# Second attention of a macaron transformer block: where its constants are made, on which engine its last norm and its key split run, and where its last rows are sent

## The chip, the cores and the metric

The kernel runs on one core of a Trainium2 chip. The metric is device time in microseconds of one execution; three runs of the kernel before gave 1813.74 us at the median, from 1812.65 to 1818.33.

## The reference

The input is 8 sequences of 512 tokens with 128 channels (4096 tokens). Six layers follow one another, each on a layer norm of its input and each added back to it: a feed-forward layer, an attention with 16 heads of width 64, the same feed-forward layer, a mixture of experts, a second attention, and the same mixture of experts again. The parts that matter here:

```python
def _L1_attn_ref(x, W_kqv, b_kqv, W_proj, b_proj, slopes):   # x: 8 x 512 x 128, H = 16, D = 8
    k, q, v = jnp.split(x @ W_kqv + b_kqv, 3, axis=-1)
    attn = jnp.einsum('bqhd,bkhd->bhqk', q, k) * (1.0 / jnp.sqrt(jnp.float32(D)))
    bias = slopes[:, None, None] * jnp.tril(rel)              # rel = j - i
    bias = jnp.where(j > i, NEG_INF, bias)
    attn = jax.nn.softmax(attn + bias[None], axis=-1)
    y = jnp.einsum('bhqk,bkhd->bqhd', attn, v).reshape(b, s, e)
    return y @ W_proj + b_proj

def _L1_ffn_ref(x, Wg, bg, W1, W2, W3):                       # E = 8 experts, TOPK = 2, hidden 512
    top_v, top_i = jax.lax.top_k(xt @ Wg + bg, TOPK)
    # a token's place in its expert is its rank in token order; beyond the capacity of 640 it is dropped
    h = jax.nn.silu(jnp.einsum('ecd,edh->ech', disp, W1)) * jnp.einsum('ecd,edh->ech', disp, W2)
    out = jnp.einsum('ech,ehd->ecd', h, W3)
    y = (softmax(top_v)[:, :, None] * sel).sum(axis=1)

x = x + 0.5 * _L1_ffn_ref(_layernorm(x), ...)
x = x + _L1_attn_ref(_layernorm(x), ...)
x = x + 0.5 * _L1_ffn_ref(_layernorm(x), ...)
```

## The kernel before

The residual `x` stays in SBUF for the whole kernel. Each layer is one or two blocks; in a block every engine has its own list of instructions, in an order written out by hand, and waits on semaphores that others raise. Between two blocks the semaphores of the finished part are cleared and all engines meet at a barrier. Products that need float32 accuracy are made from a high and a low part (`Wh`, `Wl`, `XTh`, `XTl`), three matmuls for one.

**First expert layer** (`moe("m1")`). `route` gives each token its two experts and places; GpSimd sends each group of 128 rows with two indirect DMAs into the DRAM buffer `slots`. Its last 16 sends stand at the start of the block of `experts` (the argument `last`), beside SP's loads of the first two experts' weights (L2267 to L2271). SP then waits for all sends and loads the first expert's rows (L2262). An expert e on each engine: TensorE multiplies the eight units of `W1` and `W2` (L2307 to L2309), turns the next expert's rows (L2294) and multiplies by `W3` (L2318); ScalarE and VectorE make the products `hid` (L2384), then the high and low parts of the next rows and weights (L2376, L2372). VectorE then waits for the down products, scales them (`result`, L2404), and GpSimd adds them to the tokens in DRAM with five indirect DMAs (L2250). The tokens summed this way are in `summed`.

**Second attention** (`narrow_attention`). A first block makes its constants: SP loads batch 0 of `x` (L1124), then nine small constants, then the other batches. VectorE clears `Vp` (L1145), takes the statistics of batch 0, makes the high and low parts of the key and query weights with each head's columns repeated (L1159, L1162), and the table `bias` of slope times distance, one multiplication for each of 16 heads (L1173). GpSimd makes the distances and the router's constants, and masks the table's last 128 columns (L1186). TensorE makes the row that is added to every token (L1140, L1176).

A second block does the work, in 32 steps (`QUADS`), four a batch, each with four heads. In step n:

- `project(n + 1, i)` makes keys (i = 0) and queries (i = 1) for the next step in the bank `pm`. For each of the two, ScalarE makes `Z`, the part of every second head (`low`, L1498), and VectorE subtracts it to get the rest (`stack`, L1597), so that `st` holds what the scores (L1311) contract over 32 rows. As both go through `pm`, the queries are projected when VectorE has stacked the keys.
- VectorE adds the bias to the scores and finds the maxima (L1608), ScalarE takes the exponentials (L1504), TensorE turns the probabilities of step n - 1 (`turn`, L1332) through two banks, ScalarE and VectorE copy them to `PT`, six each (L1511, L1617), and TensorE multiplies them by the values (`mix`, L1339). `back` turns the result of step n - 2, which VectorE divides (L1623, L1625) into `O`.
- Around this stand, by the step's number in its batch, work of the batch before (`forth`, `out_project`, `add`), the norm and input of the batch after (`rows_in`, `turn_in`, `take_in`, `split`), and the routing of the second expert layer for batches one and two back: the second norm (`rows`), the turned rows, logits, choice, `count`, `ranks`, `address`, and eight sends (`send`). GpSimd does these in one list per batch: count, rows in, addresses, split, sends, rows.

A norm here (`row_norm`) is: statistics on VectorE, then on GpSimd a power (L1743), four small operations of one Newton step (L1745 to L1751), and four normalisations of 128x128 (L1756). After the last step, GpSimd handles batch 6 (count, addresses, eight sends) and then batch 7 (norm, count, addresses, eight sends), and with that the block ends. `experts("m2")` follows, with no sends in its block.

## Time and profile before

| | |
|---|---|
| median of three runs | 1813.74 us |
| profiled execution | 1813.21 us, span 1811.5 us |
| TensorE busy | 1479.8 us (82%) |
| VectorE busy | 1219.0 us (67%) |
| ScalarE busy | 1053.5 us (58%) |
| GpSimd busy | 798.8 us (44%) |
| mean granted clock of TensorE | 0.912 of full speed |

Busy times are of one profiled execution. A matmul's end is modelled, so a busy TensorE can still hold small gaps. In the rows below, times are microseconds from the start of the span; PE is TensorE, PEld its weight loads, DVE VectorE, ACT ScalarE, POOL GpSimd and SP the engine that issues most DMAs. L with a number is a line of the kernel, which can be that of a helper shared by several callers. A name such as `a1`, `m1` or `m2` ahead of a tile tells the layer: second attention, first and second expert layer.

### The profile page before, as it was taken

How to read it: one execution, taken by the hardware profiler on the slowest of the kernel's cores; microseconds unless marked ns; L12 is line 12 of the kernel's file. 1: busy time of each engine (PE TensorE's matmuls, PEld its weight loads, DVE VectorE, ACT ScalarE, POOL GpSimd, SP SyncE). 2: the span in 40 equal slices, each digit the busy share in tenths (PEclk: the TensorE clock that was granted, in tenths of full speed). 3: DMA queues.
4: the chain of work that ended last, by engine and by line, in shares of the span. 5: the costliest groups of instructions: out<-in, count | busy, mean ns of one | idle time of the engine just before them, and what ended most of it. 6: DMA issues, size and time to landing. Idle time of an engine off the chain costs nothing. (4 is left out here: it accounts for less than half of the span.)

```text
span 1811.5 us, 31998 instructions
## 1 busy us (share of the span) xinstructions
PE 1479.8 (82%) x10778; PEld 1105.7 (61%) x10778; DVE 1219.0 (67%) x4792; ACT 1053.5 (58%) x2531; POOL 798.8 (44%) x1119
## 2 busy tenths in 40 slices
PE   6879999999999999969330992599999999970695
PEld 5656767676767667648220992366666666640695
DVE  6747777768777777755660554598989989960352
ACT  5667766767676767613110440498888888850341
POOL 3435554555454554510275453302533454235165
PEclk9979999999999999979655996599999999995798
DMA  3900000000000000000112443000000000000462
GB/s 114 228 1 1 1 1 1 1 1 1 1 1 1 1 1 1 2 14 1 54 42 59 110 83 69 1 2 7 19 5 16 19 14 11 2 16 4 108 122 30
DMA packets 75825, 52.88 MB, mean 29 GB/s; under 512 B 6600, under 2 KB 69834, under 8 KB 75664
## 3 DMA queue, kind: packets, MB, share of 16 engines
q1 hardware_dynamic: 59360, 40.03, 7.9%
q0 software_dynamic: 15616, 10.23, 4.0%
q8 instruction: 86, 1.41, 0.3%
q14 instruction: 75, 0.61, 0.1%
q10 hardware_dynamic: 688, 0.59, 0.1%
HBM read 28.25 MB, written 26.26 MB: 30 GB/s over the span
## 5 line engine op out<-in xcount | busy, mean ns | idle before, releaser
L818 POOL TENSOR_TENSOR a0prob<-a0prob,a0inv 128x512 f32<-128x512 f32 (+3 forms) x512 | 349.8, 720 | 325.1 <-DVE a0inv L1024 325.1
L968 ACT ACTIVATE a0prob<-a0prob,a0nm 128x512 f32<-128x512 f32 (+3 forms) x512 | 281.7, 553 | 35.2 <-DVE a0nm L1017 35.1
L1504 ACT ACTIVATE a1prob<-a1prob,a1nm 128x384 f32<-128x384 f32 (+3 forms) x512 | 252.3, 554 | 6.0 <-DVE a1nm L1608 4.7
L1608 DVE CUSTOM_DVE_ANT_0 a1prob<-a1ps,a1bias 128x256 f32<-128x256 f32 (+3 forms) x512 | 228.8, 484 | 15.1 <-issue 14.9
L1017 DVE CUSTOM_DVE_ANT_0 a0prob<-a0ps,a0bias 128x512 f32<-128x512 f32 (+3 forms) x512 | 231.2, 482 | 1.2 <-issue 1.2
L1332 PE MATMUL a1pt<-ident,a1prob 128*128 128x128 f32 x1280 | 192.3, 282 | 20.5 <-DVE a1PT L1617 19.0
L862 PE MATMUL a0pt<-ident,a0prob 128*128 128x128 f32 x1280 | 181.6, 281 | 5.2 <-POOL a0prob L818 4.5
L1332 PEld LDWEIGHTS a1pt<-ident,a1prob 128*128 128x128 f32 x1280 | 144.3, 143 | 57.7 <-DVE a1PT L1617 35.4
L862 PEld LDWEIGHTS a0pt<-ident,a0prob 128*128 128x128 f32 x1280 | 141.7, 142 | 48.9 <-POOL a0prob L818 18.2
L870 PE MATMUL a0pm<-a0PT,a0V 128*64 128x512 f32 (+3 forms) x1024 | 157.7, 444 | 0.0
L1030 DVE COPY a0PT<-a0pt 128x256 f32<-128x256 f32 (+1 forms) x256 | 136.8, 554 | 16.8 <-PE a0pt L862 16.8
L1617 DVE COPY a1PT<-a1pt 128x512 f32<-128x512 f32 (+1 forms) x192 | 114.7, 597 | 11.1 <-PE a1pt L1332 10.6
L973 ACT ACTIVATE a0PT<-a0pt 128x512 f32<-128x512 f32 x128 | 75.0, 586 | 77.1 <-PE a0pt L862 77.1
L870 PEld LDWEIGHTS a0pm<-a0PT,a0V 128*64 128x64 f32 x1024 | 65.0, 137 | 86.9 <-issue 45.7
L1511 ACT ACTIVATE a1PT<-a1pt 128x512 f32<-128x512 f32 x192 | 95.2, 522 | 38.7 <-PE a1pt L1332 35.8
L968 ACT ACTIVATION_READ_ACCUMULATOR a0prob<-a0prob,a0nm 128x1 f32 x512 | 97.6, 191 | 0.0
L840 PE MATMUL a0ps<-a0Kh,a0Qh 64*128 64x512 f32 (+3 forms) x512 | 96.8, 375 | 0.7 <-DVE a0nm L1017 0.7
L2250 POOL DMA_INDIRECT out_y<-m2res,m2token x40 | 61.7, 1544 | 70.5 <-DVE m2res L2404 52.6
L958 ACT ACTIVATE a0Qh<-a0pm 128x512 fp32r<-128x512 f32 x64 | 38.3, 599 | 87.0 <-PE a0pm L831 86.9
L2250 POOL DMA_INDIRECT summed<-m1res,m1token x40 | 61.7, 1543 | 59.0 <-DVE m1res L2404 45.0
L1339 PE MATMUL a1pm<-a1PT,a1Vp 128*32 128x512 f32 (+3 forms) x1024 | 83.1, 439 | 1.1 <-DVE a1PT L1617 1.1
L840 PE MATMUL a0ps<-a0Kh,a0Ql 64*128 64x512 f32 (+3 forms) x512 | 83.2, 322 | 0.0
(394 smaller groups left out, 3450.1 us busy)
## 6 DMA issues: line engine op xcount, KB each, us to landing
m1w<-in_W SPq DMA_DIRECT2D x24, 256.0 KB, 3.6
m2w<-in_W SPq DMA_DIRECT2D x24, 256.0 KB, 3.6
slots<-blank SPq DMA_DIRECT2D x16, 330.0 KB, 7.0
m1in<-slots SPq DMA_DIRECT2D x8, 330.0 KB, 3.4
m2in<-slots SPq DMA_DIRECT2D x8, 330.0 KB, 3.5
skew<-a0rows SPq DMA_DIRECT2D x1, 2056.0 KB, 8.9
a0bias<-skew SPq DMA_DIRECT2D x1, 2048.0 KB, 8.4
summed<-x SPq DMA_DIRECT2D x1, 2048.0 KB, 8.9
```

The costliest lines, as they stand in the source:

```text
L818: c = nc.gpsimd.tensor_tensor(s, s, inv[n % 2][a][:, i:i + 1].broadcast_to([P, (i + 1) * P]), ALU.mult)
L840: s = nc.tensor.matmul(bank[:, at:at + w], x_[p][r, q], y_[p][r, 0:w], start=(j == 0), stop=(j == 2))
L862: t = nc.tensor.transpose(pt[bank][:, o:o + P], prob[n % 2][a][:, at:at + P], ident[:])
L870: m = nc.tensor.matmul(po[a * d:(a + 1) * d, j * P:S], V[:, j, (h + a) * d:(h + a + 1) * d], PT[a][:, KEYS[j]:KEYS[j] + S - j * P], start= ...
L968: nc.scalar.activation(s, s, ACT.Exp, bias=negmax[n % 2][a][:, i:i + 1], scale=-1.0, accum_out=total[n % 2][a][:, i:i + 1]).then_inc(exp_o ...
L1017: nc.vector.tensor_tensor_reduce(out=prob[n % 2][a][:, START[i]:START[i] + w], in0=bank[:, at:at + w], in1=bias[:, n % PAIRS * 2 + a, S - ...
L1030: nc.vector.tensor_copy(PT[a][:, KEYS[j]:KEYS[j] + w], pt[k % 2][:, 0:w]).then_inc(td_ok, 1)
L1332: t = nc.tensor.transpose(bank[:, o:o + P], prob[n % 2][a][:, at:at + P], ident[:])
L1504: nc.scalar.activation(s, s, ACT.Exp, bias=negmax[n % 2][a][:, i:i + 1], scale=-1.0).then_inc(exp_ok, 1)
L1608: nc.vector.tensor_tensor_reduce(out=prob[n % 2][a][:, START[i]:START[i] + w], in0=bank[:, at:at + w], in1=bias[:, n % G4 * G4 + a, S - w: ...
L1617: nc.vector.tensor_copy(PT[a][:, KEYS[j]:KEYS[j] + w], pt[k % 2][:, 0:w]).then_inc(td_ok, 1)
L2250: nc.gpsimd.indirect_dma_start(sums, bass.IndirectOffsetOnAxis(ap=token[e % 2][:, j:j + 1], axis=0), res[e % 2][:, j, :], None, bounds_che ...
```

## The change

Four edits, made together.

1. *Constants.* A new function `narrow_constants` owns the constants' tiles and semaphores and is entered ahead of the first expert layer. Its loads go behind the first weight loads on SP, its iotas behind GpSimd's last sends, its VectorE work in seven pieces behind `weights_low` of experts 0 to 6 (`prepare`), and its mask at the end of GpSimd's list. The first block of the attention is gone. The row's matmul and addition stand at the start of the remaining block.
2. *Norms.* `scale` is split into `power` (GpSimd) and `newton` (either engine). Batch 0's Newton step and normalisations run on VectorE in the attention's block, ScalarE writes the high part of its turned input straight from PSUM, and VectorE the low part. For batch 7 of the routing norm, `last_rows` does the Newton step and normalisations on VectorE; its power stands behind batch 6's addresses and ahead of batch 6's sends.
3. *Sends.* Batch 7's eight sends move to the start of the second expert layer's block. In the loop each batch's eight sends are cut into two times four, and GpSimd's work for a batch is spread over its four steps.
4. *Keys.* ScalarE writes keys plus bias to `full` (`keys`), and GpSimd makes from it `Zk` and the stacked keys (`split_keys`); only queries go through `Z` and `stack`. TensorE projects the queries when `full` is written. The transposes `turn(m, 0, 0)` stand ahead of the waits for logits, ranks and take-in and of `back`, and ScalarE's places and take-in ahead of one copy.

To make room, `XF` lies in `blank`, `O` is one tile instead of two, and `LG` and `SEQ` hold two batches.

```diff
+        def narrow_constants(ctx, tag, scale, w_kqv, b_dup, v_bias, p_full, p_bias, pick, slope, route_on):
...
+            def distances(pool):
+                nc.gpsimd.iota(dist[:], [[1, S]], base=-(S - P), channel_multiplier=-1,
+                               allow_small_or_imprecise_dtypes=True).then_inc(b_ok, 1)
+                route_on.constants(pool)
+
+            def mask(pool):
+                pool.wait_ge(b_ok, 2)
+                nc.gpsimd.affine_select(out=bias[:, :, S - P:S], in_=bias[:, :, S - P:S], compare_op=ALU.is_ge,
+                                        fill=NEG, base=0, pattern=[[0, H], [-1, P]], channel_multiplier=1).then_inc(b_ok, 1)
...
+            def prepare(dve, k):
+
+                if k < 2:
+                    nc.vector.memset(Vp[k][:], 0.0).then_inc(chain, 1)
+                elif k == 2:
+                    dve.wait_ge(w_in, 7 * 16)
+                    nc.vector.tensor_copy(bvx[:], bv_sb[:].broadcast_to([P, P]))
+                    nc.vector.tensor_scalar(bd[:, 1, :], bd[:, 1, :], scale, None, ALU.mult).then_inc(chain, 1)
+                    weights(dve, 0)
+                elif k == 3:
+                    weights(dve, 1)
+                elif k == 4:
...
+                    dve.wait_ge(b_ok, 1)
+                    table(range(0, 4))
+                elif k == 5:
+                    table(range(4, 10))
+                elif k == 6:
+                    table(range(10, H)).then_inc(b_ok, 1)
...
+                        def split_keys(n):
+
+                            pool.wait_ge(f_ok, n + 1)
+                            if n > 0:
+                                pool.wait_ge(stk_ok, n)
+                            nc.gpsimd.tensor_scalar(Zk[:], full[:], pk[:, 0:1], None, ALU.mult).then_inc(zk_ok, 1)
+                            pool.wait_ge(zk_ok, n + 1)
+                            nc.gpsimd.tensor_tensor(st[n % 2][:, 0, :], full[:], Zk[:].bitcast(F), ALU.subtract).then_inc(stk_ok, 1)
...
+                        norm.power(pool, 0)
+                        split_keys(0)
+                        pool.wait_ge(pb_ok, 2)
+                        add_row(0)
+                        for n in range(QUADS):
+                            b, g = n // G4, n % G4
+                            if g == 1 and b + 1 < B:
+                                rows_in(b + 1)
+                            elif g == 2 and b + 1 < B:
+                                split(b + 1)
+                            elif g == 3 and b >= 1:
+                                route_on.rows(pool, b - 1)
+                            if n + 1 < QUADS:
+                                split_keys(n + 1)
+                            if g == 0 and b >= 2:
                                 route_on.count(pool, b - 2)
...
+                            elif g == 1 and b >= 2:
                                 route_on.address(pool, b - 2)
...
+                            elif g == 2 and b >= 2:
+                                route_on.send(pool, b - 2, 0, 2)
+                            elif g == 3 and b >= 2:
+                                route_on.send(pool, b - 2, 2, 4)
+                        route_on.count(pool, B - 2)
+                        route_on.address(pool, B - 2)
+                        route_on.power(pool, B - 1)
+                        route_on.rows(pool, B - 1)
+                        route_on.send(pool, B - 2)
+                        route_on.count(pool, B - 1)
+                        route_on.address(pool, B - 1)
...
+                            if m >= 0:
+                                pe.wait_ge(exp_ok, exp_no(m, (0, 0)))
+                                pe.wait_ge(ta_ok, act_no(m, 1, 0))
+                                turn(m, 0, 0)
...
                             if more:
-                                pe.wait_ge(st_ok, 2 * n + 3)
+                                pe.wait_ge(f_ok, n + 2)
                                 project(n + 1, 1)
...
+                        def keys(n):
+
+                            act.wait_ge(proj_ok, 2 * n + 1)
+                            if n > 0:
+                                act.wait_ge(stk_ok, n)
+                            nc.scalar.activation(full[:], pm[:], ACT.Identity, bias=bd[:, 0, n % G4:n % G4 + 1]).then_inc(f_ok, 1)
...
+            def last_rows(dve):
+
+                norm.newton(dve, nc.vector, B - 1)
+                dve.wait_ge(sent[(B - 1) % 2], 16 * 4 * TOPK * ((B - 1) // 2))
+                dve.wait_ge(turned_ok, B - 2)
                 for j in range(4):
-                    norm.normalise(b, j, xn[b % 2][:, j, 0:C]).then_inc(xn_ok, 1)
+                    norm.normalise(nc.vector, B - 1, j, xn[(B - 1) % 2][:, j, 0:C]).then_inc(xn_ok, 1)
...
-            experts("m2", [(arrived, 8 * TILES * TOPK) for arrived in second.sent], None, slots[1], out, second.kept, 16 * B)
+            experts("m2", [(arrived, 8 * TILES * TOPK) for arrived in second.sent], lambda pool: second.send(pool, B - 1),
+                    slots[1], out, second.kept, 16 * B)
```

## Rows read from the trace of the kernel before

**Rows 1.** Busy time by window: from:to, us, then PE, PEld, DVE, ACT, POOL.

```profile
1196.47:1209.25 12.78, 11.79 (x100) 8.00 (x99) 11.81 (x50) 12.10 (x26) 0.00 (x0) 1.00 0.00 0
1380.83:1438.60 57.77, 52.75 (x438) 36.56 (x437) 52.66 (x233) 50.69 (x106) 25.92 (x51) 1.00 0.05 15
```

**Rows 2.** Waits in the window 1150:1606: total us, times, longest us.

```profile
PE a1pt L1332 <- DVE a1PT L1617: 18.6, 28, 1.5
...
PE a1pm L1348 <- ACT a1XF L1530: 8.0, 7, 1.2
...
PE a1pm L1348 <- DVE m2LG L1853: 4.5, 6, 0.7
```

**Rows 3.** Timeline, head of the second attention: start us, us, engine, line, work.

```profile
1115.06 0.38 SPq L1124 DMA_DIRECT2D x<-summed  x1
...
1115.56 1.76 DVE L1145 MEMSET a1Vp<- 128x2048 f32 x1 [17.79 <-PEq L72]
...
1119.38 0.81 DVE L1731 BATCH_NORM_STATS2 a1nst<-x 128x6 f32<-128x128 f32 x4
...
1120.64 0.17 DVE L1737 TENSOR_SCALAR a1nve<-a1nmv 128x4 f32<-128x4 f32 x1
...
1127.92 6.42 DVE L1173 TENSOR_SCALAR a1bias<-a1dist,a1rel 128x512 f32<-128x512 f32 x16
...
1137.34 3.13 POOL L1756 TENSOR_SCALAR a1XF<-x,a1nmv,a1nrstd 128x128 f32<-128x128 f32 x4 [0.78 <-POOLq L72]
...
1150.95 1.22 PE L1311 MATMUL a1ps<-a1st 32*128 32x512 f32 x6 [1.65 <-DVE a1st L1597]
```

**Rows 4.** Timeline, tail of the second attention and start of the second experts.

```profile
1630.84 1.13 POOL L1969 DMA_INDIRECT slots<-m2rows,m2idx  x1 [0.79 <-POOL m2rows L1961]
...
1640.89 1.06 POOL L1743 TENSOR_TENSOR m2nrs<-m2nve,half 128x4 f32<-128x4 f32 x1
...
1653.37 1.04 POOL L1921 TENSOR_TENSOR m2CUM<-m2CUM,m2LAB 128x8 f32<-128x8 f32 x4 [6.95 <-DVE m2s L1913]
...
1670.98 0.97 POOL L1969 DMA_INDIRECT slots<-m2rows,m2idx  x1 [0.30 <-issue]
...
1678.90 0.35 SPq L2267 DMA_DIRECT2D m2w<-in_W  x1
...
1687.72 1.33 PE L2294 MATMUL m2pt<-ident,m2in 128*128 128x128 f32 x5 [32.20 <-DMA m2in<-slots]
```

**Rows 5.** DMA issues in 1115:1115.4: work, KB, median us to landing.

```profile
x<-summed SPq DMA_DIRECT2D x1, 256.0 KB, 2.8
```

**Rows 6.** Groups by line, DVE in 860:900: busy us, mean ns, idle before.

```profile
L154 DVE TENSOR_SCALAR m1rows<-x,m1nmv,m1nrstd 128x128 f32<-128x128 f32 x16 | 4.3, 351 | 0.1
```

**Rows 7.** Groups by line and shape, POOL in the whole span.

```profile
L1266 POOL TENSOR_TENSOR XTl<-a1XF,XTh 128x512 fp32r<-128x512 f32 x8 | 10.2, 1278 | 0.6
...
L1264 POOL CAST XTh<-a1XF 128x512 fp32r<-128x512 f32 x8 | 4.9, 610 | 21.4 <-ACT a1XF L1530 21.0
...
L719 POOL TENSOR_SCALAR a0w<-a0w 128x1024 f32<-128x1024 f32 x1 | 2.8, 2792 | 0.0
```

**Rows 8.** Groups by line, DVE and ACT in 1150:1625.

```profile
L1597 DVE SCALAR_TENSOR_TENSOR a1st<-a1pm,a1bd,a1Z 128x512 fp32r<-128x512 f32 x63 | 46.7, 741 | 3.9 <-ACT a1Z L1498 3.9
...
L1498 ACT ACTIVATE a1Z<-a1pm,a1bz,a1pk 128x512 fp32r<-128x512 f32 x63 | 48.7, 773 | 11.4 <-PE a1pm L1303 11.4
```

**Rows 9.** Timeline, one expert's start in the first expert layer.

```profile
1072.12 0.83 DVE L2404 TENSOR_TENSOR m1res<-m1po,m1share 128x640 f32<-128x640 f32 x1 [1.93 <-PE m1po L2318]
...
1073.21 0.48 DVE L2384 TENSOR_TENSOR m1hid<-m1gate,m1pu 128x320 f32<-128x320 f32 x1
...
1074.11 0.31 PE L2307 MATMUL m1pu<-m1DTh,m1wh 128*128 128x320 f32 x1
```

**Rows 10.** Timeline, first expert layer: first weight load, first turn of rows.

```profile
965.79 0.33 SPq L2267 DMA_DIRECT2D m1w<-in_W  x1
...
991.11 1.33 PE L2294 MATMUL m1pt<-ident,m1in 128*128 128x128 f32 x5 [43.28 <-DMA m1in<-slots]
```

More of the change, by code:

```diff
@@ L1242, in _ @@
                     def _(sp):
+                        rows = sums[0:TOKENS, :].rearrange("(t p) c -> p t c", p=P)
+                        for b in range(B):
+                            sp.dma_start(x[:, 4 * b:4 * b + 4, :], rows[:, 4 * b:4 * b + 4, :]).then_inc(x_in[b], 16)
                         for b in range(B):
@@ L1553, in _ @@
                             if more:
-                                low(n + 1, 0)
+                                keys(n + 1)
                             if m >= 0:
@@ L1636, in add @@
                                                     ALU.add).then_inc(x_ok, 1)
-                        stack(0, 0)
-                        stack(0, 1)
+                        dve.wait_ge(pb_ok, 1)
+                        nc.vector.tensor_tensor(row[:], row[:], po[:, 0:C], ALU.add).then_inc(pb_ok, 1)
+                        dve.wait_ge(x_in[0], 16)
+                        norm.stats(dve, 0)
+                        norm.newton(dve, nc.vector, 0)
+                        for j in range(QT):
+                            norm.normalise(nc.vector, 0, j, XI[:, j, :]).then_inc(xi_ok, 1)
+                        dve.wait_ge(xhi_ok, 1)
+                        nc.vector.tensor_tensor(XTl[:, 0:S], pm[:], XTh[:, 0:S].bitcast(F), ALU.subtract).then_inc(xlo_ok, 1)
+                        stack(0)
                         for n in range(QUADS + 1):
@@ L1818, in rows @@
             def rows(pool, b):
-                norm.scale(pool, b)
+                if b < B - 1:
+                    norm.power(pool, b)
+                    norm.newton(pool, nc.gpsimd, b)
                 if b >= 2:
@@ L1961, in address, with send @@
                 link(pool, nc.gpsimd.tensor_tensor(buf[:, :, W_MORE], d1[:, T], buf[:, :, W_SECOND], ALU.subtract))
-            def send(pool, b):
-                if b == 0:
+            def send(pool, b, first=0, end=4):
+                if b == 0 and first == 0:
                     pool.wait_ge(blanked, 16 * (2 * E + 2))
-                for j in range(4):
+                for j in range(first, end):
                     for k in range(TOPK):
@@ L1979, in router, with moe @@
             return parts
-        def moe(tag, rows_of, sums):
+        def moe(tag, rows_of, sums, beside):
             with ExitStack() as ctx:
@@ L2203, in _, with experts @@
                         places(q)
-        def experts(tag, sent, last, rows_of, sums, kept, stored):
+        def experts(tag, sent, last, rows_of, sums, kept, stored, beside=None):
             HALF = CAP // 2
@@ L2239, in _ @@
                     def _(pool):
-                        if last is not None:
-                            last(pool)
+                        last(pool)
+                        if beside is not None:
+                            beside.distances(pool)
                         for arrived, count in sent:
@@ L2253, in _ @@
                                     compute_op=ALU.add).then_inc(added, 16)
+                        if beside is not None:
+                            beside.mask(pool)
                         pool.wait_ge(added, 16 * ST * E)
@@ L2275, in _ @@
                         load_weights(1, 1)
+                        if beside is not None:
+                            beside.load(sp)
                         for arrived, count in sent:
@@ L2417, in _ @@
                                 weights_low(e + 1, 1 - e % 2)
+                                if beside is not None:
+                                    beside.prepare(dve, e)
                         result(E - 1, 1)
```

301 lines of the change are left out of this document (136 added, 165 removed).

## Prediction

> **What bounds the kernel now.** The profile puts 1811.5 us of the 1813.21 us of the profiled execution inside the span; the rest (1.7 us) lies around it and the change does not touch it. I read the views in this order: busy time by window, to see which stretches are full and which empty; waits by pair of engines inside the full stretch; the timeline across the two empty stretches.
>
> The second attention is a chain of 32 steps, one for each group of four heads. A step that carries no routing work takes 12.78 us with TensorE busy 11.79, VectorE 11.81 and ScalarE 12.10; a whole batch of four steps with routing takes 57.77 us with TensorE 52.75, VectorE 52.66, ScalarE 50.69 and GpSimd only 25.92 [rows 1]. Three engines are nearly equally full, so taking work from one can give back little. What is left over is in the waits of TensorE: 18.6 us for copies of VectorE, 8.0 us for ScalarE's take-in of the next batch and 4.5 us for VectorE's biased logits [rows 2]. Per batch that is 2.4 (18.6 over 31 steps, times 4) + 1.1 (8.0/7) + 0.8 (4.5/6) = 4.3 of the 5.0 us that TensorE is idle in one.
>
> Two stretches are serial. At the head, the first row load is issued at 1115.06 and the first scores come at 1150.95, 35.9 us later; the normalisation of batch 0 on GpSimd starts only at 1137.34, when the block that makes the constants has ended [rows 3]. At the tail, GpSimd sends batch 6 from 1630.84, begins batch 7's norm at 1640.89, counts it at 1653.37, sends its last rows until 1671.95, and only 6.95 us later does SP load the first expert's weights; TensorE turns the first rows at 1687.72 [rows 4].
>
> **Head.** New order: the row load is SP's first DMA of the block, as before, and lands after 2.8 us [rows 5], at 1117.9. VectorE has only a 128x128 add ahead of it. From the first statistic (1119.38) to the end of the variance (1120.64 + 0.17) it needs 1.43 us [rows 3]: 1119.35 with a semaphore. GpSimd's power is 1.06 [rows 4]: 1120.5. Four tiny VectorE operations at 0.17 [rows 3] with a self-wait each, about 0.22: normalising starts at 1121.4 or so. Before it started at 1137.34: 15.9 us gained. From there to the first scores was 13.61 us. Four normalisations on GpSimd, 3.13 [rows 3], become four on VectorE, 4.3/16 x 4 = 1.08 [rows 6]: -2.05. The cast 0.61 and subtraction 1.28 on GpSimd [rows 7] become one VectorE subtraction, 0.74 if it is like the stacking [rows 8]: -1.15. Keys no longer go through ScalarE (0.77) and VectorE (0.74) before the queries are projected, but through one ScalarE pass, 0.6 to 0.77 [rows 8]: -0.8 to -0.9. New length 13.61 - 2.05 - 1.15 - 0.9 = 9.5. Beside this runs GpSimd's split of the keys, a multiplication and a subtraction. The latter is 1.28 [rows 7]. The multiplication by a per-partition scalar over 128x512 is not in the trace: the cast of that shape is 0.61, half of the 1024-wide scalar product 1.4 [rows 7], four 128-wide normalisations with two such scalars 3.13 [rows 3]. I take 1.5 (nearest form is the scalar product), ends 0.6 and 3.1. The pair, 2.8, runs beside the query branch: a projection, 0.77 and 0.74. Of the 13.61, 3.13 + 1.89 + 2 x 1.51 is told by rows, and 5.6 is left for two projections, the turn and its copy, so a projection is about 1.7 and the branch 3.2. The pair is not last; at 3.1 for the product it adds 1.2. Head: -20.0 (ends -17 and -21). The seven further row loads come sooner and collide with nothing that batch 0 waits for.
>
> **Constants in the expert block.** On VectorE they go into the gap before each result, 1.93 us of waiting for the down products [rows 9]. The two memsets, 1.76 each [rows 3], fit. The remaining work took at most 1127.92 - 1120.81 = 7.1 (with a DMA wait inside) plus 6.42 for the table [rows 3], 13.5 us in five gaps that hold 9.65: 3.9 over. The first product of the next expert ends at 1073.69 and TensorE needs its bank at 1074.11 [rows 9], so 0.42 is forgiven each time: 3.9 - 2.1 = 1.8 us that TensorE really waits, as it is full in that stretch. On SP nine small DMAs, about 0.4 us of issue each like the row load's [rows 3], go behind the weight loads while SP waits for the rows; on GpSimd the iotas go behind the last sends, before a long wait for the first result. The final mask on GpSimd stands beside the last adds' landing; if that covers only part of it, it costs some 0.5, which I add. Sum +2.3 (0 to +6; the upper end if no slack counts and the mask is bare).
>
> **Steps of the attention.** VectorE loses one stacking of 0.74 per step, ScalarE's first pass becomes at best 0.17 cheaper [rows 8], TensorE loses its wait for the first stacking before projecting queries, and four transposes now go ahead of the wait for take-in, logits and ranks. VectorE falls to 52.66 - 2.96 = 49.7 a batch, TensorE's 52.75 becomes the fullest. If all 4.3 us of listed waits went, a batch would be 53.5; if the pipeline only exchanges one wait for another, nothing goes. I take half, 2.2, for seven batches' worth less the first: six at 2.2-2.4 is 14, and the eight steps of the first two batches, without routing, 0.4 each, is 3: -17. Ends 0 and 6 x 4.3 + 8 x 0.7 = -31. GpSimd gains 32 x 2.8 = 90 us of work, 11.2 per batch on 25.92: 37 of 57.77, room enough on the mean, but it works in order. Behind each split wait the count, addresses and sends; ahead of the split stand, in turn, rows in (about 7 us), the input split (1.9), the routing rows (about 6). Keys must be ready at the next step's start, some 7 us after their pass on ScalarE. The tightest chain starts where the batch's weights let the addresses go on: addresses 4.5, split 1.9, keys 2.8, four sends 5.9 (half of 10.04, and 0.79 ahead of the first [rows 4]), rows 5.6, keys 2.8: 23.5 us against some 27 until the scores that need the last. At 3.1 for the product it would be 26.7, just covered. These lengths are sums of small operations, estimates to half a microsecond.
>
> **Tail.** GpSimd ends batch 6's addresses at 1630.05 (1630.84 less 0.79 [rows 4]); the power follows at once instead of behind eight sends: 1631.1. VectorE: four tiny operations 0.9, four normalisations 1.1: 1633.1. From normalised rows to count were 6.95 us of other engines [rows 4]: labels at 1640.1. Meanwhile GpSimd sends batch 6, 1632.1 to 1642.1, and counts then: 11.3 us earlier than 1653.37. The sends hide the labels with 2 us to spare. Addresses ended at 1671.95 - 10.04 - 0.79 = 1661.1; now at 1649.9. The block ends there, without the eight sends. Block change 6.95 [rows 4], plus 0.6 for one more set of semaphores cleared: SP loads weights at 1657.5. The sends of batch 7 now run beside these loads. In the first expert layer, where 16 sends stand there, 991.11 - 965.79 = 25.3 us pass from SP's first load to the first turn [rows 10]; eight sends fewer (10.04 + 0.2) leave 15.1: turn at 1672.6 instead of 1687.72. Tail: -15.1 (ends -11 and -17).
>
> **Sum.** 1813.2 - 20.0 + 2.3 - 17 - 15.1 = 1763.4. The profiled execution is 0.5 under the median of the runs, so the forecast is 1764.
>
> **Rivals.**
> *Balanced engines.* Work taken from VectorE returns as another wait; or GpSimd beside VectorE slows both. For: the three figures of a step within 0.3 us. Against: GpSimd's 1.28 us subtraction keeps its mean in the middle of a full VectorE, eight of them [rows 7]. Head and tail stay: 1764 + 17 = 1781. Beside it stands the Trainium skill ("Perfetto Trace Analysis", Optimizing Scalar/DVE Operations): moving work between those two engines "might not help", as they share a port; by that rule this is the result.
> *TensorE's own floor is reached*: all listed waits go, -31 instead of -17: 1750. Against: ScalarE, 50.0 a batch, must then idle under 3.5 us.
> *The second expert layer starts as slowly as the first*: eight sends fewer do not shorten the stretch from SP's first load to the first turn, because the weights' traffic or the new block's start sets it, and it takes 25.3 instead of 15.1: 1764 + 10 = 1774. Against: the first layer's 25.3 is nearly all send issues.
> *Slower: keys late.* If the product on GpSimd takes far more than any row suggests, the first scores of each of 31 steps wait for it and nothing of the 17 is won: 1781 and what the wait adds. The pair has about 7 us, so the kernel turns slower than before from a pair of 7 + 32/31 = 8.0 us on. At a pair of 9: 1781 + 2 x 31 = 1843. Against: even four two-scalar normalisations plus the subtraction are 4.4.
>
> **Chances.** Forecast 0.58, balanced 0.2, floor 0.12, tail 0.07, keys late 0.03. Range 1744 to 1785. What the measurement can tell from no change is 0.3%, 5.4 us. Faster 0.96, within 0.01, slower 0.03.
>
> **What would show it.** First row load to first scores 16 us instead of 35.9; five of seven results in the first expert layer late by 0.1 to 0.8 us; four-step batches of 55 to 56 us with a GpSimd product near 1.5 us and no wait of the score matmuls for GpSimd; batch 7's normalisations on VectorE near 1.1 us in all; 15 us from the second layer's first weight load to its first turn. It is wrong if the score matmuls wait for GpSimd's subtraction, if batches stay at 57.8, or if the first turn comes 25 us after the loads.

## The result and the profile after

Four runs of the changed kernel gave 1787.05 us at the median (1782.44 to 1789.18), against 1813.2 for the kernel before (1809.71 to 1818.33, four runs): ratio 0.985, 95% interval 0.9819 to 0.9881. The forecast was 1764, its range 1744 to 1785. The direction is right, the gain is about half of what was forecast. The profiled execution took 1789.18 us (span 1787.0) where the one of before took 1813.21.

Cut at the same marks in both traces, the 24.0 us between the two profiled executions fall as follows:

| stretch | predicted | before | after | difference |
|---|---|---|---|---|
| start to the first expert layer's first weight load | 0 | 965.79 | 968.60 | +2.8 |
| from there to the first row load of the attention | +2.3 | 149.27 | 151.13 | +1.9 |
| from there to the first scores | -20.0 | 35.89 | 15.92 | -20.0 |
| first scores to the last step's division | -17 | 468.68 | 474.03 | +5.3 |
| from there to the first turn of the second expert layer | -15.1 | 68.09 | 52.71 | -15.4 |
| from there to the end, and around the span | 0 | 125.5 | 126.8 | +1.3 |

One term failed, the steps of the attention: 22 us worse than forecast. The other three terms came within half a microsecond; 2.8 us lie ahead of everything that was changed, and 1.3 behind it. The table is of one profiled execution each; that of the changed kernel lies 2.1 us above the median of its runs.

The head in the timeline of after (start us, us, engine, line, work), which answers to [rows 3]:

```profile
1119.73 5.83 SPq L1242 DMA_DIRECT2D x<-summed  x8
...
1122.68 0.87 DVE L1774 BATCH_NORM_STATS2 a1nst<-x 128x6 f32<-128x128 f32 x4 [1.82 <-DMA x<-summed]
...
1126.13 1.11 DVE L1803 TENSOR_SCALAR blank<-x,a1nmv,a1nrstd 128x128 f32<-128x128 f32 x4
...
1132.30 1.58 POOL L1254 TENSOR_SCALAR a1Zk<-a1dist,a1pk 128x512 fp32r<-128x512 f32 x1 [7.00 <-ACT a1dist L1523]
...
1133.97 1.27 POOL L1256 TENSOR_TENSOR a1st<-a1dist,a1Zk 128x512 fp32r<-128x512 f32 x1
...
1135.65 0.80 PE L1332 MATMUL a1ps<-a1st 32*128 32x512 f32 x2 [1.75 <-DVE a1st L1631]
```

Normalising starts at 1126.13, 6.4 us after the first row load is issued (predicted 6.3), and the first scores wait for VectorE's stacking of the queries, not for GpSimd's 2.9 us on the keys. From the start of the normalisation to the first scores pass 9.5 us, as predicted. Here the new way of the keys does gain something: in the profiles of the kernels below with the keys made by ScalarE and VectorE the head takes 16.4 to 16.7 us, in all others that have the new head 15.6 to 15.9. The tail of after, beside [rows 4]:

```profile
1622.07 1.11 DVE L1803 TENSOR_SCALAR m2rows<-x,m2nmv,m2nrstd 128x128 f32<-128x128 f32 x4
...
1629.90 0.15 DVE L1972 TENSOR_TENSOR m2s<-m2m 128x4 f32<-128x4 f32 x1
...
1630.77 0.97 POOL L2028 DMA_INDIRECT slots<-m2rows,m2idx  x1 [0.30 <-issue]
...
1631.75 1.07 POOL L1980 TENSOR_TENSOR m2CUM<-m2CUM,m2LAB 128x8 f32<-128x8 f32 x4
...
1646.50 0.35 SPq L2330 DMA_DIRECT2D m2w<-in_W  x1
...
1656.99 0.97 POOL L2028 DMA_INDIRECT slots<-m2rows,m2idx  x1 [0.30 <-issue]
...
1659.22 0.95 SPq L2325 DMA_DIRECT2D m2in<-slots  x2
...
1662.39 1.33 PE L2359 MATMUL m2pt<-ident,m2in 128*128 128x128 f32 x5 [28.45 <-DMA m2in<-slots]
```

The count of batch 7 (L1980) stands right behind batch 6's last send: VectorE had its labels ready 1.7 us earlier (L1972). From the first weight load to the first turn pass 15.9 us (predicted 15.1).

Now the steps, whose length is read from one division of VectorE (`RECIPROCAL a1inv`) to the next: window, us, then PE, PEld, DVE, ACT, POOL busy, granted clock. First a step without routing, then one routing batch of four, of after:

```profile
1182.36:1195.78 13.42, 12.08 (x100) 7.99 (x98) 11.35 (x49) 12.08 (x27) 2.86 (x2) 1.00 0.01 2
...
1369.16:1385.01 15.85, 14.20 (x116) 9.63 (x114) 14.63 (x72) 12.32 (x28) 6.05 (x12) 1.00 0.01 1
1385.01:1398.73 13.72, 12.87 (x108) 8.78 (x106) 11.68 (x51) 12.95 (x28) 10.08 (x22) 1.00 0.01 2
1398.73:1413.13 14.40, 12.75 (x108) 8.90 (x106) 13.27 (x58) 11.81 (x26) 11.73 (x18) 1.00 0.13 39
1413.13:1426.91 13.78, 13.07 (x112) 9.21 (x110) 11.45 (x49) 13.10 (x28) 9.69 (x10) 1.00 0.06 21
```

Against [rows 1] the step without routing grew from 12.8 to 13.4 us, though VectorE has 0.46 us less to do in it; the batch takes 57.75 us as before. GpSimd's product takes 1.57 us (predicted 1.5). The list of all waits of TensorE in 1150:1600, beside [rows 2]:

```profile
PE a1pt L1353 <- DVE a1PT L1651: 20.2, 30, 1.5
PE a1pt L1353 <- ACT a1PT L1542: 10.1, 21, 1.0
PE a1ps L1332 <- DVE a1nm L1642: 2.6, 6, 0.4
PE a1pm L1360 <- DVE a1PT L1651: 1.1, 3, 0.4
```

The waits for take-in (8.0) and logits (4.5) are gone, as the edit wanted. The 18.6 us for VectorE's copies are 20.2, and the waits for ScalarE's copies, 0.6 us before, are 10.1.

### The profile page after: what moved, and what is told of

It is laid out like the page before. It is cut to its first block and busy times, and to the rows that moved or that the text cites. A ratio compares the mean times of both kernels' runs of the same rounds, so it can differ in the third digit from the quotient of the medians.

```text
span 1787.0 us, 32091 instructions
## 1 busy us (share of the span) xinstructions
PE 1488.5 (83%) x10778; PEld 1110.1 (62%) x10778; DVE 1208.9 (68%) x4777; ACT 1050.7 (59%) x2531; POOL 882.8 (49%) x1165
## 5 line engine op out<-in xcount | busy, mean ns | idle before, releaser
L1642 DVE CUSTOM_DVE_ANT_0 a1prob<-a1ps,a1bias 128x256 f32<-128x256 f32 (+3 forms) x512 | 228.7, 485 | 15.7 <-issue 15.6
L1353 PE MATMUL a1pt<-ident,a1prob 128*128 128x128 f32 x1280 | 198.2, 285 | 31.5 <-DVE a1PT L1651 21.0
L1254 POOL TENSOR_SCALAR a1Zk<-a1dist,a1pk 128x512 fp32r<-128x512 f32 x32 | 50.3, 1571 | 85.1 <-ACT a1dist L1523 83.3
```

The costliest lines, as they stand in the source:

```text
L1353: t = nc.tensor.transpose(bank[:, o:o + P], prob[n % 2][a][:, at:at + P], ident[:])
L1642: nc.vector.tensor_tensor_reduce(out=prob[n % 2][a][:, START[i]:START[i] + w], in0=bank[:, at:at + w], in1=bias[:, n % G4 * G4 + a, S - w: ...
```

## The experiments

Lengths between divisions, in us, each of one profiled execution (the usual value where a batch repeats); "first to last" is the whole of 31 intervals. In most profiles the granted clock of TensorE fell to 0.50 for a moment once to three times in that stretch (last section), and each fall made one or two neighbouring intervals longer, by 1.1 to 1.6 us in all. "Less falls" is first to last without this excess over the usual intervals.

| kernel | no routing | batch: 1st, 2nd, 3rd, 4th | first to last | less falls | median (runs) |
|---|---|---|---|---|---|
| before | 12.8 | 15.62, 14.21, 14.22, 13.74 | 436.3 | 434.7 | 1813.2 (4) |
| changed | 13.4 | 15.85, 13.74, 14.40, 13.79 | 440.7 | 438.0 | 1787.05 (4) |
| old order | 12.8 | 16.32, 14.21, 14.24, 13.74 | 440.6 | 439.0 | 1782.63 (4) |
| keys on VectorE | 13.4 | 15.36, 13.73, 14.42, 13.79 | 439.0 | 435.0 | 1782.95 (4) |
| both undone | 12.8 | 15.61, 14.21, 14.23, 13.74 | 434.9 | 434.9 | 1783.81 (4) |
| mixed order | 12.8 | 15.84, 13.73, 14.01, 13.97 | 437.0 | 435.4 | 1782.92 (4) |
| mixed order, keys on VectorE | 12.8 | 15.36, 13.73, 14.01, 13.97 | 434.1 | 432.6 | 1780.47 (5) |

Of two kernels that differ by 2 us or less the medians tell nothing: the runs of each kernel of this table spread over 2 to 9 us. Where the clock does not fall, the intervals repeat to 0.02 or 0.03 us from batch to batch, so the verdicts below go by them.

**Old order** (the transposes `turn(m, 0, 0)` and ScalarE's copies back in their old places, keys still on GpSimd).

```diff
-                            if m >= 0:
-                                pe.wait_ge(exp_ok, exp_no(m, (0, 0)))
-                                pe.wait_ge(ta_ok, act_no(m, 1, 0))
-                                turn(m, 0, 0)
...
                                 back(m - 1)
                             if m >= 0:
+                                pe.wait_ge(exp_ok, exp_no(m, (0, 0)))
+                                pe.wait_ge(ta_ok, act_no(m, 1, 0))
+                                turn(m, 0, 0)
                                 pe.wait_ge(ta_ok, act_no(m, 0, 2))
```

> The changed kernel with the old order of the transposes turn(m, 0, 0) (behind back) and of ScalarE's places and take-in (behind the second copy); keys still split on GpSimd. Order theory: the reordering puts a wait for ScalarE's copy ahead of back, so VectorE's division comes 0.63 us later in each plain step and nothing was won in the others; with the old order a plain step is 12.8 us instead of 13.42 and a batch 57.2 to 57.8 instead of 57.78, the whole kernel 3 to 10 us under the changed one. Key-split theory: the loss comes from the keys' way over GpSimd; then the plain step stays at 13.4 and the time does not move by more than 2 us.

**Keys on VectorE** (order of the change, keys made by ScalarE's `Z` and VectorE's `stack` as before).

```diff
-                                split_keys(n + 1)
...
                                 turned(m, 1, 1)
+                            if more:
+                                stack(n + 1, 0)
                             if m >= 0:
                                 turned(m, 2, 2)
```

> The changed kernel with the keys split by ScalarE and VectorE as before; the new order of transposes stays. Order theory: the second stacking fits into the time in which VectorE now waits for TensorE's transposes (20.0 us in all against 8.4), so plain steps stay at 13.4 and the kernel is within 5 us of the changed one. Key-split theory: plain steps fall back to 12.8 and the kernel gains 5 us or more.

**Both undone** (the two diffs above together; head, constants and tail of the change kept).

> Both undone: the attention's steps as before, with the new head, tail and constants. Both theories: plain step 12.8, batch 57.8, first scores to last division 468 to 470 us instead of 474; the kernel about 5 us under the changed one. If it stays at 474, the loss comes from GpSimd's new distribution over the steps or from the single O.

**Mixed order** (early transposes only where they stand ahead of a wait).

```diff
-                            if m >= 0:
+                            if m >= 0 and (n % G4 != 3 and n > G4):
                                 pe.wait_ge(exp_ok, exp_no(m, (0, 0)))
...
                                 back(m - 1)
+                            if m >= 0 and not (n % G4 != 3 and n > G4):
+                                pe.wait_ge(exp_ok, exp_no(m, (0, 0)))
+                                pe.wait_ge(ta_ok, act_no(m, 1, 0))
+                                turn(m, 0, 0)
```

> The new place of turn(m, 0, 0) only in steps where TensorE waits for logits, ranks or take-in ahead of back, the old one in plain steps and in the fourth step of each batch. Order theory: plain steps 12.8 and fourth steps as before, the others as in the changed kernel; 3 to 5 us under the changed kernel, and not better than the full old order unless the early place really covers those waits. Key-split theory: no movement.

These four part the two edits. With both undone the steps are those of before to one or two hundredths (12.8; 15.61, 14.21, 14.23, 13.74), so nothing else in the change touches them. The order alone, with keys on VectorE, costs 0.6 us in a step without routing, gains 0.25 and 0.48 in the first two intervals of a batch, and loses 0.2 in the third. Over the whole stretch these nearly cancel: without the falls of the clock it is 0.2 us longer (435.0 against 434.9, before rounding 0.18). GpSimd's keys gain nothing in any interval and cost 0.5 us (new order) or 0.7 us (old order) in the first of each of six batches: 3.0 us over the stretch in the new order (438.0 against 435.0). The medians of these kernels do not settle any of this. Two expectations missed in part: a batch in the old order takes 58.5 us, not 57.2 to 57.8, and in the mixed order the fourth interval is 0.23 longer than before and the third 0.2 shorter, so the two trade time.

Why the order costs is to be seen in the timeline of a step without routing. The changed kernel:

```profile
1194.03 0.44 PE L1353 MATMUL a1pt<-ident,a1prob 128*128 128x128 f32 x2 [0.62 <-DVE a1PT L1651]
...
1194.67 0.63 PE L1353 MATMUL a1pt<-ident,a1prob 128*128 128x128 f32 x4 [0.21 <-ACT a1PT L1542]
...
1195.14 0.60 PE L1369 MATMUL a1pm<-ident,a1OT 128*128 128x128 f32 x4
...
1195.78 0.26 DVE L1659 RECIPROCAL a1inv<-a1pm 128x16 f32<-128x16 f32 x1 [0.72 <-PE a1pm L1369]
```

and the mixed order with keys on VectorE:

```profile
1194.07 0.44 PE L1350 MATMUL a1pt<-ident,a1prob 128*128 128x128 f32 x2 [0.62 <-DVE a1PT L1650]
...
1194.35 0.60 PE L1366 MATMUL a1pm<-ident,a1OT 128*128 128x128 f32 x4
...
1194.78 0.82 PE L1350 MATMUL a1pt<-ident,a1prob 128*128 128x128 f32 x6
1195.02 0.25 DVE L1658 RECIPROCAL a1inv<-a1pm 128x16 f32<-128x16 f32 x1
```

The four transposes, with their wait of 0.21 us for ScalarE's copy, put `back` (L1369, L1366) from 0.28 to 1.11 us behind the start of the two before it; VectorE stands idle 0.72 us ahead of the division, and all its later work moves. Where `back` would wait for take-in or logits anyway, the same place is a gain.

Why the removed stacking gains nothing is seen two microseconds behind a division, in before's VectorE:

```profile
1198.45 0.69 DVE L1617 COPY a1PT<-a1pt 128x512 f32<-128x512 f32 x1 [0.30 <-PE a1pt L1332]
1199.06 0.74 DVE L1597 SCALAR_TENSOR_TENSOR a1st<-a1pm,a1bd,a1Z 128x512 fp32r<-128x512 f32 x1
1199.71 0.41 DVE L1617 COPY a1PT<-a1pt 128x256 f32<-128x256 f32 x1
```

and in that of after:

```profile
1184.44 0.69 DVE L1651 COPY a1PT<-a1pt 128x512 f32<-128x512 f32 x1
...
1185.66 0.42 DVE L1651 COPY a1PT<-a1pt 128x256 f32<-128x256 f32 x1 [0.54 <-PE a1pt L1353]
```

The second copy starts 1.26 us behind the first with the stacking between them, 1.22 us without: its transposes are not ready sooner. The order of the transposes is not the reason. At the same place it is 1.26 against 1.22 us in the new order too (keys on VectorE, changed), and 1.27 against 1.23 in the mixed one. The 0.74 us of work had stood in the place of a wait.

What is left is the 0.5 us in a batch's first interval. The timeline of after there:

```profile
1371.59 1.56 POOL L1254 TENSOR_SCALAR a1Zk<-a1dist,a1pk 128x512 fp32r<-128x512 f32 x1 [5.37 <-ACT a1dist L1523]
...
1373.23 1.29 POOL L1256 TENSOR_TENSOR a1st<-a1dist,a1Zk 128x512 fp32r<-128x512 f32 x1
...
1373.87 0.70 DVE L1952 TENSOR_TENSOR m2OH<-m2EQ,m2r 128x32 f32<-128x32 f32 x1
...
1374.49 0.16 DVE L1953 COPY m2rows<-m2r 128x4 f32<-128x4 f32 x1
```

A 128x32 product of the router's choice takes 0.70 us and ends within 0.05 us of GpSimd's subtraction. Three runs test whether that is it.

**No split** (the changed kernel without GpSimd's two operations; it leaves out the separation of the even heads' keys from the odd ones').

```diff
-                            nc.scalar.activation(full[:], pm[:], ACT.Identity, bias=bd[:, 0, n % G4:n % G4 + 1]).then_inc(f_ok, 1)
+                            nc.scalar.activation(st[n % 2][:, 0, :], pm[:], ACT.Identity, bias=bd[:, 0, n % G4:n % G4 + 1]).then_inc(f_ok, 1)
...
-                                split_keys(n + 1)
```

> The changed kernel without GpSimd's key product and subtraction: ScalarE writes keys plus bias straight into the stacked tile. It leaves out the separation of the even heads' keys from the odd ones', so the scores are others; the instructions on TensorE, VectorE and ScalarE are the same. Theory (GpSimd's 1.57 + 1.29 us of work at the start of a batch's routing holds up a VectorE operation with two SBUF inputs): the first interval of a routing batch falls from 15.85 to 15.36 us, the value measured with the keys' split on VectorE; plain steps stay at 13.42; the intervals g1 to g3 stay at 13.74, 14.40, 13.79; in all 4 us less than the changed kernel. Rival (the new form of ScalarE's key pass or its earlier handshake is the cause): it stays at 15.85. Rival (the score products wait for GpSimd): plain steps fall below 13.42 as well.

**Shadow** (as the last, but GpSimd goes on working, on `Zk` and `full` alone).

```diff
-                            nc.gpsimd.tensor_tensor(st[n % 2][:, 0, :], full[:], Zk[:].bitcast(F), ALU.subtract).then_inc(stk_ok, 1)
+                            nc.gpsimd.tensor_tensor(full[:], full[:], Zk[:].bitcast(F), ALU.subtract).then_inc(stk_ok, 1)
```

> As the run before (keys straight from ScalarE into the stacked tile, so the separation of the heads is left out), but GpSimd still does its product and its subtraction at the same moment of every step, on a scratch tile that no other engine reads or waits for. Theory (VectorE is blocked by GpSimd's running instruction, not by a wait for its result): the first interval of a routing batch is 15.85 us again, and the one-hot product of VectorE with two SBUF inputs takes 0.70 us instead of 0.19. Rival (somebody waits for GpSimd's result): 15.36 us, as in the run without any GpSimd work.

**Pieces** (the changed kernel, subtraction in four).

```diff
-                            nc.gpsimd.tensor_tensor(st[n % 2][:, 0, :], full[:], Zk[:].bitcast(F), ALU.subtract).then_inc(stk_ok, 1)
+                            for q in range(4):
+                                u = nc.gpsimd.tensor_tensor(st[n % 2][:, 0, q * P:q * P + P], full[:, q * P:q * P + P], Zk[:, q * P:q * P + P].bitcast(F), ALU.subtract)
+                            u.then_inc(stk_ok, 1)
```

> The changed kernel with GpSimd's key subtraction cut into four of 128 columns, raised once at the end. If VectorE's operation with two SBUF inputs is held until the running GpSimd instruction ends, it waits for a piece of about 0.35 us only: its duration falls from 0.70 to between 0.2 and 0.5 us, and the first interval of a routing batch from 15.85 to about 15.5. Rival (it is held until GpSimd has no more work): duration 0.70 or more, interval 15.85 or, since four instructions take longer, above.

| kernel | product (L1952 in the changed kernel), median ns | batch's 1st interval | median (4 runs) |
|---|---|---|---|
| no split | 189 | 15.33 | 1781.96 |
| shadow | 697 | 15.84 | 1781.87 |
| pieces | 284 | 15.74 | 1783.35 |
| old order, keys on GpSimd | 916 | 16.32 | 1782.63 |

Nobody waits for GpSimd in the shadow, and the 0.5 us are there; without GpSimd's instructions they are gone. It is the running instruction that holds VectorE. (The medians of the two don't tell them apart; first to last division the shadow took 440.7 and the kernel without the split 437.6 us, with two falls of the clock in each.) In the old order the product is 0.73 us too long and the interval 0.71. In the pieces the product fell as expected, but the interval only by 0.11 us, less than expected. The timeline of the pieces has the rest:

```profile
1367.28 1.71 POOL L1257 TENSOR_TENSOR a1st<-a1dist,a1Zk 128x128 fp32r<-128x128 f32 x4
...
1367.92 0.28 DVE L1954 TENSOR_TENSOR m2OH<-m2EQ,m2r 128x32 f32<-128x32 f32 x1
...
1368.13 0.47 DVE L1955 COPY m2rows<-m2r 128x4 f32<-128x4 f32 x1
...
1368.51 0.68 DVE L1644 CUSTOM_DVE_ANT_0 a1prob<-a1ps,a1bias 128x512 f32<-128x512 f32 x1
```

The product gets in after one piece, and then the small copy of 0.16 us is held 0.31 us by the next. The maxima (L1644), which read PSUM and SBUF, run at their usual 0.68 beside GpSimd. The Trainium skill ("SBUF — State Buffer", SBUF: two separate sides) describes this: VectorE and GpSimd share a pair of ports as an "exclusive lock", taken for a whole instruction, which concerns VectorE's operations with two SBUF inputs, and copies in a two-port mode. The numbers here agree: 0.70 and 0.92 for a product of 0.19, 0.47 for a copy of 0.16.

**Mixed order with keys on VectorE.**

Its edit is that of the mixed order and that of the keys on VectorE together.

> The changed kernel with the keys' split back on VectorE, and the early place of the first transposes kept only in steps whose number in the batch is not 3, from the second batch on; elsewhere the old place. If the costs of the two edits are independent and add, plain steps are 12.8 us, a routing batch 15.36 + 13.73 + 14.01 + 13.97 = 57.07 us against 57.78 in the changed kernel, first to last division 434 us against 440.7, and the median 4 to 7 us below the changed kernel's 1787, so 1780 to 1783, ratio to the kernel before 0.982. Rival (the early transposes gain only because GpSimd's split unloads VectorE): a batch stays at 57.5 or more.

Both costs add: 57.07 us a batch and 12.8 a step. From first to last division the profile has 6.6 us less than that of the changed kernel, but 1.2 of these are one fall of the clock more in the latter; without the falls it is 5.4 us (432.6 against 438.0), where the two edits alone gave 2.6 and 3.0. The median is 1780.47 us (1778.94 to 1782.45), ratio 0.9815, interval 0.9802 to 0.9828. It is the lowest median of the kernels that compute all of the reference; the interval overlaps with those of the four kernels ahead of it in this section (0.9804 to 0.9837 for the old order, for one), so that it is the fastest rests on the intervals between divisions.

**Mixed order with no split at all.**

Its edit is that of the mixed order and that of the run without a split together, and it leaves out the same separation.

> The mixed order of transposes with the keys written by ScalarE straight into the stacked tile: neither VectorE nor GpSimd separates the keys of even and odd heads, and that separation is left out. Against the kernel with mixed order and the split on VectorE it takes 0.74 us of VectorE work out of each step and puts nothing in its place. Theory (that work stands where VectorE would wait for transposes): plain steps stay at 12.8 us and a routing batch at 57.07. Rival (VectorE's load bounds the step, as the prediction assumed in part): plain steps fall by 0.3 to 0.7 us and a batch by 1 to 3 us.

Steps of 12.8 us and a batch of 15.33, 13.74, 14.01, 13.97: VectorE's 0.74 us a step are worth 0.03 us a batch at most, even with nothing in their place. The new order gives the same (15.33 without the split, 15.36 with the keys on VectorE, the rest alike). The median was 1776.7 us (1771.53 to 1777.49), lower than these steps allow against 1780.47, since first to last division takes 433.9 and 434.1. In its profile the lead is there already at the first expert layer's first weight load, 963.1 against 968.1, in the part that all these kernels share.

**Sends in the attention's block.**

```diff
                         route_on.address(pool, B - 1)
+                        route_on.send(pool, B - 1)
...
-            experts("m2", [(arrived, 8 * TILES * TOPK) for arrived in second.sent], lambda pool: second.send(pool, B - 1),
+            experts("m2", [(arrived, 8 * TILES * TOPK) for arrived in second.sent], lambda pool: None,
```

> The changed kernel with batch 7's eight sends back at the end of the attention's block. Theory of the tail: the sends (10.0 us from first to last end) end at 1649.9, the change of block takes 6.9 us as before, and from SP's first weight load to the first turn pass 8.8 us as in the kernel before, where no sends stand beside the loads: first turn at 1665.7 instead of 1662.4, so last division to first turn 56.0 instead of 52.7 us, 3.3 us slower. Rival (the sends beside the loads are hidden wholly): 10 us slower. Rival (the gain of the tail is all in the norm's place): no difference.

From last division to first turn 57.1 us instead of 52.7: 4.4 us, against 3.3 expected. From SP's first load to the first turn pass 8.8 us, as expected; what came later than expected is that load. The timeline of that kernel, whose last division is at 1598.56:

```profile
1646.88 0.35 SPq L2331 DMA_DIRECT2D m2w<-in_W  x1
...
1655.70 1.33 PE L2360 MATMUL m2pt<-ident,m2in 128*128 128x128 f32 x5 [32.96 <-DMA m2in<-slots]
```

The median of this kernel, 1782.26 (1780.7 to 1791.62, ratio 0.9845, interval 0.982 to 0.987), is no longer than the changed kernel's, although its tail is: in its profile the last division stands at 1598.56 instead of 1604.95 in the repetition below, 3.6 us of it already at the first expert layer's first weight load. So the 4.4 us rest on the trace, not on the medians.

**Last norm on GpSimd** (`rows` there has the power, the Newton step and the normalisations of every batch).

```diff
-                        route_on.power(pool, B - 1)
-                        route_on.rows(pool, B - 1)
                         route_on.send(pool, B - 2)
+                        route_on.rows(pool, B - 1)
...
-                        route_on.last_rows(dve)
```

> The changed kernel with the routing norm of the last batch (power, Newton step, normalisations) back on GpSimd behind batch 6's eight sends; batch 7's sends stay in the next block. Theory of the tail: the count of batch 7 comes 11.3 us later (33.7 us after the last division as in the kernel before, instead of 22.1) and with it the first turn: last division to first turn 52.7 + 11.5 = 64 us, the kernel 11 us slower. Rival (the loads of weights or the sends in the block set the first turn): less than 8 us.

64.3 us from last division to first turn, 11.6 more, and 1797.41 us at the median (1794.12 to 1799.26), 12.4 more than the repetition. In its timeline GpSimd's part of the norm is back, and the 6.95 us of [rows 4] with it:

```profile
1627.52 3.14 POOL L1801 TENSOR_SCALAR m2rows<-x,m2nmv,m2nrstd 128x128 f32<-128x128 f32 x4
...
1637.62 1.04 POOL L1977 TENSOR_TENSOR m2CUM<-m2CUM,m2LAB 128x8 f32<-128x8 f32 x4 [6.95 <-DVE m2s L1969]
```

So the tail's 15.4 us are 11.6 of the norm and its place and some 4 of the sends (each undone alone costs 11.6 and 4.4, together 0.6 more than the whole).

**The changed kernel again**, beside the last variants.

> The changed kernel itself once more, beside the variants. By the sum of its stretches against the kernel with mixed order and keys on VectorE (440.7 against 434.1 us from first to last division, the rest alike) it should be 6 to 7 us above that kernel's 1780.5, so 1787. Rival: single executions differ by several microseconds in the parts ahead of the second attention, which all these kernels share, and the medians of few runs carry that: then 1783 is as likely, while its step intervals stay at 13.42 and 15.85, 13.74, 14.40, 13.79 us.

1785.06 us (1784.08 to 1786.37), ratio 0.9837, interval 0.9821 to 0.9852, with the same intervals as the first time. It is 4.6 us above the mixed order with keys on VectorE, not the 6 to 7 expected. The expectation was made from 440.7 and 434.1 us, which have the falls of the clock in them; without these the stretches differ by 5.4.

## Why the prediction was wrong

- *Head, -20.0*: right in the sum (35.89 to 15.92). Three parts were bounds from rows of like operations, and GpSimd's key product, taken at 1.5 between 0.6 and 3.1, measured 1.57.
- *Constants, +2.3*: 1.9 between first weight load and row load. The first expert layer's last result comes 1.6 us later behind its first weight load (132.75 against 131.16 us; the prediction had 1.8), and five of the seven distances between results are 0.2 to 0.5 us longer; 0.3 follows behind it (predicted 0.5 for the mask). In the thirteen profiles with this edit that stretch took 150.35 to 152.11 us, against 149.27 in that of before: +1.1 to +2.8.
- *Tail, -15.1*: -15.4, and the two runs above split it.
- *Steps, -17*: the failing step of the prediction, measured +5.3, of which 3.3 belong to the change and 2.1 go with the granted clock (next point). "I take half" of TensorE's waits gave it, and no single wait was followed to what comes behind it. Batches stayed at 57.8 us, which the prediction itself named as a sign of being wrong. Three things make it up. The early transposes take the waits of `back` away and gain 0.5 us in each of the five full routing batches, but they lose as much ahead of these and behind them, where there is less to wait for: in sum +0.2, where the prediction counted a gain. For each of the eight steps of the first two batches the prediction counted -0.4. Two intervals among them are without routing and take-in and grew by 0.6 each: a gain was put where the trace of before has no wait to fill, since such a step has none of the waits of `back` in [rows 2]. The six intervals up to the third batch's first step together grew by 1.7 us. The key stacking of VectorE was counted as 2.96 us a batch off a nearly full engine; VectorE had nothing to do behind it but wait for transposes, and the runs put it at 0.03. And GpSimd's new work holds VectorE 0.5 us in each of six batches, 3.0 in all, which the prediction had only as a rival ("GpSimd beside VectorE slows both") and set aside with the 1.28 us mean of GpSimd's own subtraction [rows 7]. That row could not show it: where GpSimd is the one that goes first, the time is lost on VectorE.
- *Where the +5.3 lie*: 0.9 ahead of the first division, 1.65 in the first six intervals, 0 in the five full routing batches, 1.65 in the last five intervals (the same edits, with less routing to fill), and 1.2 from the granted clock, which fell in two places of after and one of before (last section). The 0.9 can't be put down to the change either. From first scores to first division the same kernel took 33.3 us in this profile, 32.1 in its repetition and 30.9 in the run with the sends in the attention's block, whose steps are the same; the granted clock rose from 0.50 to 1.00 at 23.2, 20.2 and 17.5 us behind the first scores. Before took 32.4, with the rise at 19.1.
- *The rivals*: nearest came "balanced engines" at 1781, and its rule from the Trainium skill, that such a move "might not help", held for the keys: they cost 3.0 us. In the profiled execution (1789.2) the rest of the way is the 5.3 by which the steps became longer and not equal, and the 2.8 ahead of the change; the median of the runs lies 2.1 lower. The chance of 0.2 was too small, and the range ended 2 us too low.

## What to carry to other kernels

Work taken off an engine is worth what the next instruction on that engine does not have to wait: look at what releases it before counting the microseconds. An instruction pulled forward pays where it stands ahead of a wait and costs most of its length (here 0.6 us a step for 0.8 us that `back` came later) where it stands ahead of the chain's next link, so give it its early place only in the steps that have the wait. Before moving work to GpSimd, look which VectorE operations with two inputs in SBUF, and which copies, will run beside it.

## What the runs showed of the hardware

VectorE's small SBUF operations were held up by GpSimd instructions in flight, as told above: 0.19 us became 0.70 to 0.92, while maxima that read PSUM went on at their usual speed.

TensorE's clock fell in some steps. In the run without the split, one third interval took 15.31 us instead of 14.42, and the next 14.23 instead of 13.78. The windows (us, PE, PEld, DVE, ACT, POOL, then granted clock, DMA share and GB/s):

```profile
1351.00:1352.00 1.00, 0.55 (x5) 0.31 (x3) 0.96 (x9) 1.00 (x3) 0.34 (x1) 1.00 0.87 260
1352.00:1353.00 1.00, 0.00 (x0) 0.00 (x0) 1.00 (x4) 0.18 (x1) 0.90 (x2) 1.00 0.00 0
1353.00:1354.00 1.00, 0.95 (x6) 0.95 (x7) 1.00 (x4) 0.38 (x1) 0.69 (x4) 0.65 0.00 0
1354.00:1355.00 1.00, 1.00 (x6) 1.00 (x6) 0.08 (x2) 0.89 (x2) 0.99 (x3) 0.50 0.07 16
1355.00:1356.00 1.00, 1.00 (x6) 0.57 (x4) 0.67 (x3) 0.59 (x2) 1.00 (x2) 0.50 0.00 0
1356.00:1357.00 1.00, 1.00 (x5) 0.73 (x4) 1.00 (x9) 0.40 (x2) 1.00 (x2) 0.65 0.00 0
1357.00:1358.00 1.00, 1.00 (x10) 0.90 (x8) 0.44 (x5) 0.61 (x1) 0.82 (x2) 1.00 0.00 0
```

TensorE waits 1.5 us for VectorE's copies, which stand behind the second norm's statistics. Then the granted clock is 0.50 (1.2 of 2.4 GHz) for about three microseconds. In every kernel here, old order or new, the same wait of 1.5 us stands in the third interval of each of seven batches, 98 times in fourteen profiles; 17 times the clock fell behind it, and otherwise it stayed at 1.00. One fall more, in the kernel before, came in a first interval behind two waits of 0.7 and 0.56 us (at 1453.3 us). What decides that was not found; each fall made the one or two intervals around it 1.1 to 1.6 us longer, and none to three occurred in a profiled execution.

The part ahead of the first expert layer's first weight load, the same in all fourteen profiled kernels, ended between 963.1 and 968.6 us. That is about as much as the variants differ in all their steps (432.6 to 439.0 us), and the reason why the steps were compared in the traces.
